# Five chained convolutions: another order of tasks, reads and warming in the ramp-up, and a last store in two halves

**Profiler page.** How to read it: one execution, slowest core, us unless ns; L and a number is a source line. 1 busy time by engine, 2 the same in 40 slices (tenths; PEclk the granted TensorE clock), 3 DMA queues, 4 the chain that set the end, 5 groups by cost and what they waited for, 6 DMA issues and landing times.

```text
span 444.6 us, 17360 instructions; the slowest of 8 cores (441.5 to 444.6 us)
## 1 busy us (share of the span) xinstructions
PE 417.9 (94%) x7816; PEld 170.7 (38%) x7816; DVE 286.9 (65%) x503; ACT 314.6 (71%) x507; POOL 133.0 (30%) x204
## 2 busy tenths in 40 slices
PE   0588999999999999999999999999999999999995
PEld 0233353343433434433433343443433334353452
DVE  5997899888667766676667766656764415141515
ACT  6988968899868769695878769695867245252930
POOL 0001250212804073242604163222805042142231
PEclk9989999999999999999999999999999999999999
DMA  8732311006060322306060422403020201101115
GB/s 197 249 112 85 110 50 49 3 4 191 4 190 4 86 108 58 137 4 190 4 193 1 120 76 53 140 4 120 3 96 4 97 1 48 51 29 72 58 40 190
DMA packets 14906, 35.94 MB, mean 81 GB/s; under 512 B 1648, under 2 KB 2416, under 8 KB 14832
## 3 DMA queue, kind: packets, MB, share of 16 engines
q1 hardware_dynamic: 14832, 34.83, 25.5%
HBM read 18.05 MB, written 16.78 MB: 78 GB/s over the span
## 4 chain that ended last, share of the span: by engine, by line
PE 90%; DVE 3%; DMA 3%; issue 1%; POOL 1%; ACT 1%; SPq 0%; DVEq 0%; POOLq 0%
PE psum L395 52%; PE psum L436 33%; PE psum L360 2%; PE psum L495 2%; DMA x_in<-in_x 2%; POOL t L1051 1%; DVE o L905 1%; DMA out<-o 1%; DVE mag L807 1%; ACT t L620 0%; DVE mag L815 0%; DVE q L832 0%; PE psum L409 0%; POOL t L1060 0%; DVE t L866 0%
## 5 line engine op out<-in xcount | busy, mean ns | idle before, releaser
L395 PE MATMUL psum<-t,w 64*64 64x512 f32 (+2 forms) x2112 | 230.5, 581 | 0.0
L436 PE MATMUL psum<-t,w 32*32 32x512 f32 (+3 forms) x4224 | 149.3, 580 | 2.3 <-ACT t L604 1.4
L395 PEld LDWEIGHTS psum<-t,w 64*64 64x64 f32 x2112 | 78.2, 132 | 143.8 <-issue 140.7
L1051 POOL TENSOR_SCALAR t<-t,cst 128x16 f32<-128x16 f32 (+3 forms) x96 | 49.2, 535 | 269.0 <-ACT t L620 199.4
L620 ACT ACTIVATE t<-psum,cst 128x1024 f32<-128x1024 f32 (+33 forms) x48 | 51.5, 1102 | 89.1 <-PE psum L395 49.4
L436 PEld LDWEIGHTS psum<-t,w 32*32 32x32 f32 x4224 | 70.9, 103 | 67.7 <-issue 48.5
L657 ACT ACTIVATE hid<-logs,cst,gain 128x64 f32<-128x64 f32 (+31 forms) x256 | 89.6, 453 | 0.0
L905 DVE SCALAR_TENSOR_TENSOR o<-psum,b_out,t 128x256 f32<-128x256 f32 (+31 forms) x126 | 51.6, 480 | 46.1 <-issue 38.9
L882 DVE SCALAR_TENSOR_TENSOR t<-psum,cst,t 128x512 f32<-128x512 f32 x64 | 43.6, 744 | 33.0 <-PE psum L436 20.3
L866 DVE TENSOR_SCALAR t<-psum,cst 128x1024 f32<-128x1024 f32 (+16 forms) x25 | 23.0, 945 | 59.7 <-PE psum L395 33.6
L1082 POOL TENSOR_TENSOR t<-t,early 128x240 f32<-128x240 f32 (+29 forms) x60 | 43.1, 749 | 16.3 <-ACT early L634 16.1
(11 more groups left out here) (53 smaller groups left out, 217.6 us busy)
## 6 DMA issues: line engine op xcount, KB each, us to landing
out<-o SPq DMA_DIRECT2D x64, 256.0 KB, 3.6
x_in<-in_x SPq DMA_DIRECT2D x31, 516.0 KB, 5.7
w<-in_w SPq DMA_DIRECT2D x4, 192.0 KB, 7.0
x_in<-in_x SPq DMA_DIRECT2D x2, 258.0 KB, 3.5
raw<-in_w SPq DMA_DIRECT2D x1, 192.0 KB, 2.6
cst<-in_const SPq DMA_DIRECT2D x1, 152.5 KB, 10.6
```

The costliest lines, as they stand in the source:

```text
L395: mm = pe.matmul(put[HALF * z:HALF * (z + 1), 2 * band + p, lo:lo + n], big_w[lanes, band, dx], cols(src, lanes, 2 * band + z), start=begi ...
L436: mm = pe.matmul(put[at:at + QUAD, 2 * band + p, lo:lo + n], small_w[lanes, band, dx], cols(src, lanes, 2 * band + z), start=begin and dx ...
L1051: a = pool.tensor_scalar(edge, edge, cst[:, keep:keep + 1], None, ALU.mult)
```

**Starting point.**

- device time, median of 3 runs: 445.86 us (445.67 to 446.15)
- profiled execution, its own time: 446.36 us
- span of its slowest core: 444.6 us (cores 441.5 to 444.6)
- mean granted TensorE clock of that core: 0.994
- PE busy: 417.9 us (94%)
- ACT busy: 314.6 us (71%)
- DVE busy: 286.9 us (65%)
- POOL busy: 133.0 us (30%)
- PE idle, released by DVE `q` (first warming): 16.7 us
- PE idle, released by ACT `b_out`: 1.8 us
- PE idle, released by ACT `t` (L604): 1.4 us
- PE idle, released by POOL `t`: 0.8 us

**Computes.**

```python
x = conv(posit_round(x), posit_round(W0)) + b0
for w1, b1, w2, b2 in (layer1, layer2):
    x = conv(relu(conv(x, w1) + b1), w2) + b2 + x
rel = tril(idx[:, None] - idx[None, :])
pos = maximum(rel.max(-1), abs(L_multiplier * init_L))[:, None]
nd = log(abs(c * rel) + 1) / (log(abs(c * pos) + 1) + 1e-6)
x = x + (relu(nd[..., None] * W1[0] + b1) @ W2 + b2).transpose(2, 0, 1)
```

**Patch.** Task (0,2) is issued between the small and the large products of (2,0) and leaves its old place. For the first two chunks of convolution 0 ScalarE evacuates three of the four slots and VectorE one, instead of two each. The first warming has five rounds instead of four and begins when two parts are rounded, not three; three new rounds follow the small `flat` product, and the warming before (1,0) has three rounds instead of two and no longer waits for `b_out` (task (1,0) waits for it within its second band). `flat` and `b_out` move forward in ScalarE's program, and its and VectorE's orders in the ramp-up change. The last chunk's results go to the free input buffer instead of `o`, so that they wait for no store; its last slot is computed and stored in two halves.

```diff
--- before.py
+++ after.py
@@ -44,8 +44,10 @@
 
 RING_I, BASE_I, TWICE_I = 12, 4, 4
 FILLING = 4
+THREE = 2
+WITHIN = (2, 0)
 SHARED = 1
-WARM = (4, 2)
+WARM = (5, 3, 3)
 RING_S = 8
 RING_Q = 12
 FLAT_I, FLAT_S = RING_I * PITCH, RING_S * PITCH
@@ -239,6 +241,10 @@
         q_rows = rows_of(q)
         t_rows = [rows_of(tile) for tile in t]
 
+        def out_of(c):
+
+            return x_in[:, 0:SLOTS, 0:BANK] if c == CHUNKS - 1 else o[:]
+
         def place_i(r):
             return (r + BASE_I) % RING_I
 
@@ -271,7 +277,11 @@
                 if not 0 <= c < CHUNKS:
                     return
                 sp.wait_ge(read_out[4], SLOTS * c + n + 1)
-                sp.dma_start(out[c, :, n, :], o[:, n, :]).then_inc(out_stored[n], 16)
+                half = BANK // 2 if (c, n) == (CHUNKS - 1, SLOTS - 1) else BANK
+                sp.dma_start(out[c, :, n, 0:half], out_of(c)[:, n, 0:half]).then_inc(out_stored[n], 16)
+                if half < BANK:
+                    sp.wait_ge(read_out[4], SLOTS * CHUNKS + 1)
+                    sp.dma_start(out[c, :, n, half:], out_of(c)[:, n, half:]).then_inc(out_stored[n], 16)
 
             sp.dma_start(raw[:], w0).then_inc(w0_landed, 16)
             load(0)
@@ -301,7 +311,7 @@
             store(CHUNKS - 1, 2)
             store(CHUNKS - 1, 3)
             for n in range(SLOTS):
-                sp.wait_ge(out_stored[n], 16 * CHUNKS)
+                sp.wait_ge(out_stored[n], 16 * (CHUNKS + (n == SLOTS - 1)))
 
         @block.tensor
         def _(pe):
@@ -362,6 +372,8 @@
                 mm.then_inc(bias_done, 1)
 
             def between(l, i):
+                if (l, i) == WITHIN:
+                    conv(0, 2)
                 if l == 4 and not shares_bias(i):
                     bias(i)
                 for c in range(SHARE_FROM, SHARE_TO):
@@ -387,6 +399,8 @@
                         lo, n, cols = window(0, dx)
                         if begin and dx == 0 and band == 1:
                             wait_for_banks(l, i, 1)
+                            if (l, i) == (1, 0):
+                                pe.wait_ge(b_out_step, 2)
                             if l == 1:
                                 pe.wait_ge(read_out_band1[0], min(i, CHUNKS - 1) + 1)
                         for p in range(2):
@@ -503,7 +519,6 @@
                 elif l in (1, 3):
                     if l == 1 and i == 0:
                         pe.wait_ge(weights_landed[1], 16)
-                        pe.wait_ge(b_out_step, 2)
                     if l == 3 and i == 0:
                         pe.wait_ge(weights_landed[3], 16)
                     if (l, i) == (3, CHUNKS):
@@ -530,19 +545,21 @@
 
 
             pe.wait_ge(w0_landed, 16)
-            pe.wait_ge(q_ready, 3)
+            pe.wait_ge(q_ready, 2)
             keep_warm(0, WARM[0])
             pe.wait_ge(flat_ready, 1)
             for quad in range(SLOTS):
-                mm = pe.matmul(psum[QUAD * quad:QUAD * (quad + 1), 1, 0, 0:1], wm[0:HALF, :], flat[0:HALF, :],
+                mm = pe.matmul(psum[QUAD * quad:QUAD * (quad + 1), 1, SLOTS - 1, 0:1], wm[0:HALF, :], flat[0:HALF, :],
                                start=True, stop=True, skip_group_check=True)
             mm.then_inc(flat_done, 1)
+            keep_warm(0, WARM[1])
             pe.wait_ge(cleared, 1)
             for s in range(-1, LAST + 1):
                 for l, i in order_of(s):
+                    if (l, i) == (0, 2):
+                        continue
                     if (l, i) == (1, 0):
-                        pe.wait_ge(b_out_step, 2)
-                        keep_warm(1, WARM[1])
+                        keep_warm(1, WARM[2])
                     conv(l, i)
 
         @block.scalar
@@ -601,7 +618,8 @@
                 if c >= 3:
 
                     act.wait_ge(read_out[2], c - 2)
-                act.activation(chunk_i(0, c)[:, 0:2], banks_by_row(0, c)[:, 0:2], ACT.Identity, bias=b[:, 0:1], scale=1.0
+                slots = slice(0, 3 if c < THREE else 2)
+                act.activation(chunk_i(0, c)[:, slots], banks_by_row(0, c)[:, slots], ACT.Identity, bias=b[:, 0:1], scale=1.0
                                ).then_inc(read_out[0], 1)
                 if c >= FILLING:
                     act.activation(chunk_i(0, c)[:, 2:4], banks_by_row(0, c)[:, 2:4], ACT.Identity, bias=b[:, 0:1], scale=1.0
@@ -675,21 +693,21 @@
             sign(2)
             distance(3)
             lower(3)
+            act.wait_ge(consts_landed, 16)
+            act.activation(flat[:], ml[:, 1:2], ACT.Relu).then_inc(flat_ready, 1)
+            act.activation(b_out[:, 0:1], b[:, 4:5], ACT.Identity, bias=ml[:, 2:3], scale=1.0).then_inc(b_out_step, 1)
             magnitude(4)
             sign(3)
+            act.wait_ge(b_out_step, 1)
+            act.wait_ge(flat_done, 1)
+            act.activation(b_out[:, 1:2], psum[:, 1, SLOTS - 1, 0:1], ACT.Identity, bias=b_out[:, 0:1], scale=1.0).then_inc(b_out_step, 1)
             distance(4)
             lower(4)
-            act.wait_ge(consts_landed, 16)
-            act.activation(flat[:], ml[:, 1:2], ACT.Relu).then_inc(flat_ready, 1)
             magnitude(5)
             sign(4)
+            evacuate_aligned(0)
+            distance(5)
             lower(5)
-            evacuate_aligned(0)
-            act.activation(b_out[:, 0:1], b[:, 4:5], ACT.Identity, bias=ml[:, 2:3], scale=1.0).then_inc(b_out_step, 1)
-            act.wait_ge(b_out_step, 1)
-            act.wait_ge(flat_done, 1)
-            act.activation(b_out[:, 1:2], psum[:, 1, 0, 0:1], ACT.Identity, bias=b_out[:, 0:1], scale=1.0).then_inc(b_out_step, 1)
-            distance(5)
             magnitude(6)
             sign(5)
             lower(6)
@@ -697,35 +715,38 @@
             magnitude(7)
             evacuate_shifted(1, 0)
             evacuate_aligned(1)
+            sign(6)
             distance(7)
-            sign(6)
             lower(7)
             sign(7)
             magnitude(8)
             lower(8)
             evacuate_shifted(1, 1)
-            act.activation(absc[:, 0:1], scl[:, 0:1], ACT.Abs).then_inc(ln_step, 1)
-            act.activation(absc[:, 1:2], scl[:, 1:2], ACT.Abs, scale=scl[:, 2:3]).then_inc(ln_step, 1)
-            evacuate_aligned(2)
             distance(8)
             sign(8)
             magnitude(9)
+            evacuate_aligned(2)
             lower(9)
+            distance(9)
             sign(9)
+            magnitude(10)
+            act.activation(absc[:, 0:1], scl[:, 0:1], ACT.Abs).then_inc(ln_step, 1)
+            act.activation(absc[:, 1:2], scl[:, 1:2], ACT.Abs, scale=scl[:, 2:3]).then_inc(ln_step, 1)
+            evacuate_shifted(1, 2)
+            lower(10)
+            sign(10)
+            magnitude(11)
+            evacuate_shifted(3, 0)
             act.wait_ge(ln_step, 1)
             act.wait_ge(rel_step, 3)
             act.activation(logs[:], logs[:], ACT.Ln, scale=absc[:, 0:1], bias=cst[:, C_ONE:C_ONE + 1]).then_inc(logs_ready, 1)
             act.wait_ge(norm_step, 1)
             act.activation(norm[:, 1, :], norm[:, 0, :], ACT.Ln, scale=absc[:, 0:1],
                            bias=cst[:, C_ONE:C_ONE + 1]).then_inc(ln_step, 1)
-            distance(9)
-            magnitude(10)
-            evacuate_shifted(1, 2)
-            lower(10)
-            sign(10)
-            evacuate_shifted(3, 0)
             evacuate_aligned(3)
-            take(11)
+            distance(10)
+            lower(11)
+            sign(11)
             take(12)
             magnitude(13)
             evacuate_shifted(1, 3)
@@ -870,7 +891,8 @@
             def evacuate_first(c):
 
                 dve.wait_ge(conv_done[0], c + 1)
-                dve.tensor_scalar(chunk_i(0, c)[:, 2:4], banks_by_row(0, c)[:, 2:4], b[:, 0:1], None,
+                slots = slice(3 if c < THREE else 2, SLOTS)
+                dve.tensor_scalar(chunk_i(0, c)[:, slots], banks_by_row(0, c)[:, slots], b[:, 0:1], None,
                                   ALU.add).then_inc(read_out_band1[0], 1)
 
             def residual(c):
@@ -891,21 +913,23 @@
                     dve.wait_ge(bias_added, c - SHARE_FROM + 1)
                 if c < CHUNKS - 1:
                     dve.wait_ge(conv_done[4], c + 1)
-                o_rows = o[:].rearrange("p n (r w) -> p n r w", w=WB)
+                o_rows = out_of(c).rearrange("p n (r w) -> p n r w", w=WB)
                 for n in range(SLOTS):
                     if c == CHUNKS - 1 and n == 0:
                         dve.wait_ge(last_band0_done, 1)
                     if c == CHUNKS - 1 and n == 2:
                         dve.wait_ge(conv_done[4], CHUNKS)
-                    if c >= 1:
+                    if 1 <= c < CHUNKS - 1:
                         dve.wait_ge(out_stored[n], 16 * c)
                     m = lower_blocks(c, n // 2)
-                    for k, (lo, hi) in enumerate([(0, m), (m, WB)]):
-                        if lo < hi:
```

(51 more changed lines are left out.)

**Estimate beforehand.** TensorE was taken to set the time, with gains only in the first 50 us and last 6: 0.6 us left from the ramp-up plus 0.6 us at the end, 445.86 - 1.2 = 444.7 us, range 442.8 to 447.0.

**After the run.** The edit cost 1.1% of the run time.

| | before | after |
|---|---|---|
| device time, median | 446.0 us | 451.65 us |
| ratio of after to before | | 1.0112 (1.0094 to 1.0131) |
| profiled execution, its own time | 446.36 us | 452.33 us |
| span of its slowest core | 444.6 us | 449.8 us |

The kernel became slower by 1.1%, about 5 us. Medians in us are taken over all runs, and one of the four of the kernel after was slow (527.83 us; the other three have a median of 450.97 us), while every ratio uses the fast runs alone. The forecast was 444.7 us, with a range up to 447.0.

A forecast was written before the change was run, and what follows sets the result against it.

The forecast's parts named there:

- The head start of the ramp-up: Ramp-up: first product of layer 1 at 25.0 us instead of 29.0, (1,1) at 35.4 instead of 37.7, 2.3 us gained.
- The pause: Ahead of (2,0), now issued before (0,2): TensorE stands still for about 2.5 us.
- The 1.75 us of (0,2) come on top: Behind the start of (2,0): moved (0,2) adds 1.75 us, leaving 0.6 us of the 2.35 gained.
- The clock: Behind two 2.5 us pauses: half clock might cost about 1.7 us each; not in the 444.7 us sum.
- the strongest way to the other side: Two 2.5 us pauses each bring a half-clock stretch costing about 1.7 us, giving 448.1 us; slower was given 0.18.
- two pauses feared: TensorE's two waits of 2.5 us, longer than the 1.75 us after which the clock fell to 0.53.
- From there the same matmuls run without pauses: After (2,0) and (0,2): TensorE's matmuls stay the same without pauses, so the 0.6 us left is kept.
- The end: Last 6 us: another buffer and two halves for the last slot save about 0.6 us.
- 0.35 us wait for a store: Kernel's end: the last slot waits 0.35 us for a store, then takes 0.75 us in one piece.

**Why the prediction was wrong.**

The main cause of the loss is the move of (0,2), the third convolution of layer 0, behind the small products of (2,0). It used to run while ScalarE, VectorE and GpSimd evacuated and masked (1,1), which (2,0) has to wait for. (2,0) starts no sooner without it, so TensorE now stands still for 3.31 us there, (0,2) comes on top later, and on seven of the eight cores the clock falls to half behind the pause. The kernel before with this move alone took 451.27 us, a ratio of 1.0112, as much as the whole change, though 1.5 us of it was a wait for the input of (0,3) that the changed kernel does not have. The changed kernel with (0,2) back, and VectorE's last two steps for its input ahead of the evacuation, took 446.92 us, a ratio of 1.0010; with those two steps moved alone the ratio was 1.0089.

- **The head start of the ramp-up: right on the core that was read, but not on the mean.** The forecast had the first product of layer 1 at 25.0 us instead of 29.0, (1,1) at 35.4 instead of 37.7, and kept 2.35 us of head start for (2,0), which would then start at 43.75. On core 1 they start at 25.88, 34.63 and 43.87, against 29.01, 37.58 and 46.10 before. But core 1 was one of four cores of the kernel before whose clock had fallen at about 26 us; on the mean of the eight, (1,1) starts 1.2 us sooner (34.5 against 35.8) and (2,0) only 0.5 us sooner (43.8 against 44.3).
- **The pause: foreseen, sized too small, and without effect on core 1.** The forecast said 2.5 us, from the kernel before. It is 3.31 us. GpSimd's two mask instructions took 1.64 us instead of 0.89: the change put VectorE's subtract and place, each with two inputs from SBUF, beside them. With these two put first the mask took 1.14 us and the pause 2.81 us. The Trainium skill, in "SBUF — State Buffer", section "Who interferes with whom", says that a VectorE instruction with two SBUF inputs contends with a GpSimd instruction that reads SBUF. The trace agrees, 1.64 against 0.89 us for the same mask. On core 1 the longer pause is made up by the sooner start of (1,1), as (2,0) starts at 43.87 and not at 43.75.
- **"The 1.75 us of (0,2) come on top": 2.1 us.** From the start of (2,0) to the first bias product of the main loop it takes 67.9 us with (0,2) in its old place and 70.0 us with it moved, on the cores that keep full clock.
- **The clock: the step that failed.** The forecast's sum took full clock behind the pauses and named the fall only as the strongest way to the other side, at 448.1 us, inside no term of the sum. The pause of 3.31 us was followed by 3.4 us at half clock on three cores, 6.8 us on four, none on one. Those cores take 71.3 to 71.5 and 72.5 to 72.8 us for the stretch that takes 70.0 us at full clock, so the term that was put at nothing is 1.4 to 1.6 us on the three, 2.5 to 2.8 us on the four, and 1.9 us on the mean. In the kernel's time it is about 2.0 us: with the pause filled by warming matmuls the ratio was 1.0044, and with the pause left, but the code moved by as many matmuls elsewhere, 1.0088. The warning stood in the profile of before: a wait of 1.75 us, and in its windows 0.53 of the clock behind it. Of the two pauses feared, only this one came in that size; the other, ahead of (1,1), was 1.80 us, and the clock read 1.00 behind it on every core. The Trainium skill, in "TensorE: Matmul & The Clock Gate", section "What's actually happening", puts it so: "the default state is throttled, and activity releases the throttle." By that, a pause can cost time behind its end too, and the trace agrees (0.50 of the clock from 46 to 52 us, with TensorE busy throughout).
- **"From there the same matmuls run without pauses": wrong by 1.1 us.** In the small products of (3,16), one of the last tasks, TensorE now stalls for up to 1.4 us, with no releaser in the profile. Twenty one-column matmuls in an idle stretch of the ramp-up made this stall vanish (8.95 instead of 10.3 us between the two last bias products). So it hangs on where the code lies, not on what the kernel computes there. Each stall of this kind in the traces ends 1.2 to 1.6 us behind the end of a transfer of the instruction queue, which points to a late fetch of instructions; no run changed the fetch alone.
- **The end: 0.6 us forecast, none found.** With the old end put back the kernel took 450.77 us, a ratio of 1.0109 against 1.0112, but a difference of 0.6 us would not show in these two. The traces show that the forecast read its 0.35 us wait for a store from one of the two cores that had it: up to VectorE's last instruction the new end takes 1.6 us behind TensorE on every core, the kernel before 1.5 us on six cores and 1.9 us on two, a mean of 1.6 as well. From there to the span's end, in which the last stores land, it takes 3.8 us in the kernel after and 3.3 us in the kernel before; in the four other kernels with the new end it takes 2.9 to 3.6 us on the mean, so this is scatter at least in part, and its cause was not settled.

In sum, by the marks of the traces, means over the cores. The forecast had the first bias product 0.6 us sooner than before (2.35 gained, 1.75 lost); it comes 3.4 us later (115.6 against 112.2): 0.5 us are gained up to the start of (2,0), (0,2) on top costs 2.1 us, and the clock 1.9 us. Behind it come 0.4 us in the main loop, 1.1 us for the stall and 0.6 us behind TensorE. That is 5.5 us, for a measured 5.0 us (1.12% of 446).

**What to carry over.**

A task that looks movable may be the cover of a wait: before it is moved, ask what the engine will do in the time that it filled. The pause that is left does not add to the sum where the next task waits for the same event either way (8.5 us from (1,1) to (2,0) with and without (0,2) between them); the task's own time and the clock behind the pause do. Where a trace already shows a lower granted clock behind a pause, a longer pause belongs into the sum with that price and not into the margin. A head start or a wait that is read from one core has to be looked up on the others: here the 2.35 us and the 0.35 us of the forecast were those of four and of two cores out of eight. A difference of 1 us between kernels whose code has other lengths can be a stall that belongs to neither idea; a few tiny matmuls in an idle stretch tell, and so do the transfers of the instruction queue ahead of it.

**What was not expected of the hardware.**

- The same pause of 3.31 us was followed by 0, 3.4 or 6.8 us at half clock on cores that run the same program; also within the kernel before, the wait of about 2 us ahead of the warming was followed by half clock on cores 1, 2, 4 and 6 and not on 0, 3, 5 and 7, whose first bias product came 1.4 to 3.3 us sooner (110.7 to 111.3 against 112.7 to 114.0 us). Nor does the length of the pause decide alone: 3.31 us was followed by half clock on 18 of 24 cores of three kernels (seven, seven and four of eight), 2.81 us on three of eight, 2.58 us on six of eight. So a pause has its price by something that these traces do not show, and the slowest of eight cores sets the time.
- VectorE's side of the same contention: a subtract with two inputs that takes 0.70 us elsewhere took 2.28 us beside GpSimd's copy of 2.23 us. Core 1 of the kernel after, timeline:

```profile
52.43 2.23 POOL L1102 COPY t<-t 128x2064 f32<-128x2064 f32 x1 [8.70 <-DVE t L895]
52.93 2.28 DVE L836 TENSOR_TENSOR mag<-mag,big 128x1032 bf16<-128x1032 bf16 x1
```

- A stall of TensorE of up to 1.4 us, ended by nothing that the profile shows, came and went with 20 matmuls of one column placed some 400 us earlier. It and the other stalls of its kind, 36 in the traces of this study, end 1.2 to 1.6 us behind the end of a transfer of the instruction queue.
